# A bidirectional selective scan: the order of softplus, GpSimd inputs, skip products, warm-up and the last products

### What is the reference?

```python
xn = _layernorm(x)
# Mamba block, once forward and once on the reversed sequence
x, z = split(einsum('ed,bld->bel', in_proj_w, xn))        # 256 channels each
u = silu(causal_conv4(x) + conv_b)
x_dbl = einsum('bdl,kd->bkl', u, xproj_w)                 # 8 step inputs, B (16), C (16)
delta = softplus(dtproj_w @ x_dbl[:, :r] + dt_bias)
dA = exp(delta * A); dBx = delta * Bm * u                 # 16 states per channel
h[l] = dA[l] * h[l-1] + dBx[l]
y = (sum_n h * Cm + Dp * u) * silu(z)
mamba = out_proj_w @ (y_forward + y_backward)
# linear layer: Hadamard, 4-bit rounding of the activations, ternary weights
ffn = quantise(xn @ H) @ ternary(weight).T
out = x + mamba + ffn
```

### What was edited?

Five things are moved or altered. ScalarE issues softplus_log after the first half of slot 3's decays and not before. GpSimd issues the inputs of q = 3 in slot 4, after the first product of that slot, and not in slot 3; in d=1 the scales follow them. TensorE issues the skip product of h = 1 of d = 0 in slot 3 and not in slot 2, and the sums of slot 0 and 1 now each open their bank of y, with their own wait on y_read. VectorE makes its last product ahead of gate_y of half 0. The warm-up has 32 matmuls and not 16.

```diff
@@ ScalarE, unit @@
                 for s in range(SLOTS):
-                    if s == 3 and nxt:
-                        softplus_log(V)
                     decays(b, d, s, 0)
...
                     if s == 3:
+                        if nxt:
+                            softplus_log(V)
                         inputs_t(d, U, 2, 2)
@@ VectorE, end @@
             batches(dve, body)
-            gate_y(NB - 1, 0)
             dve.wait_ge(scan_done, NJ * PER_B * NB)
             nc.vector.tensor_tensor(hst[RING - 1][:, 2:NJ, :], hst[RING - 1][:, 2:NJ, :], c_rep[1][:, NQ - 1:NQ, :].broadcast_to([P, 2, L]), ALU.mult).then_inc(last_prod, 1)
+            gate_y(NB - 1, 0)
             gate_y(NB - 1, 1)
@@ GpSimd, unit @@
-                    if s == 3:
-                        if nxt:
-                            make_du(e, V)
+                    if s == 3 and nxt:
+                        make_du(e, V)
+                    if s == 4:
+                        if d == 1:
+                            max_known(b)
                         inputs_free(U, 3)
                         inputs_t(d, 3)
-                    if s == 4 and d == 1:
-                        max_known(b)
-                        scales(b)
+                        if d == 1:
+                            scales(b)
@@ TensorE @@
-            def skip_products(b, d):
+            def skip_products(b, d, hs):
...
-                for h in range(NH):
-                    if d == 0 and h == 1:
-                        wait(pe, y_read, 2 * b)
-                    mm(y[:, h, :], skip[:, d, h, :], u[d][:, h, step], start=d == 0 and h == 1, stop=False, skip_group_check=True)
+                for h in hs:
+                    mm(y[:, h, :], skip[:, d, h, :], u[d][:, h, step], start=False, stop=False, skip_group_check=True)
...
-                if s == 0 and d == 0:
-                    wait(pe, y_read, 2 * b - 1)
+                if q == 0 and d == 0:
+                    wait(pe, y_read, 2 * b - 1 + h)
...
-                             start=d == 0 and s == 0, stop=d == 1 and q == NQ - 1, skip_group_check=True)
+                             start=d == 0 and q == 0, stop=d == 1 and q == NQ - 1, skip_group_check=True)
...
-            warm(16)
+            warm(32)
...
                     if s == 2:
-                        skip_products(b, d)
+                        skip_products(b, d, (0,) if d == 0 else (0, 1))
...
                         if d == 0:
                             z_proj(b, 0, delta_ready, V + 1)
+                            skip_products(b, d, (1,))
```

### What did one profiled run look like?

The page is one execution under the profiler, slowest core; times in us unless marked ns, Lnnn a source line. Parts: engine busy times, 40 slices in busy tenths (PEclk is TensorE's granted clock), DMA queues, the critical chain, the costliest instruction groups (busy, mean ns, idle before and its releaser), DMA issues.

```text
span 857.1 us, 12046 instructions
## 1 busy us (share of the span) xinstructions
PE 741.5 (87%) x3921; PEld 374.1 (44%) x3921; DVE 796.5 (93%) x855; ACT 778.0 (91%) x1436; POOL 728.5 (85%) x355
## 2 busy tenths in 40 slices
PE   7868979889898889989899798979989888997895
PEld 4434344353543436444453435435354443634262
DVE  4859899999999899998999989999999989999997
ACT  3699998999989999999999999899999999999880
POOL 0277989798998989899798989979899898989996
PEclk9968999999999999999999999999999999999799
DMA  6537035080532608043170703507072250806200
GB/s 189 144 59 169 19 92 119 4 185 4 145 76 66 123 4 197 28 123 62 51 175 4 177 12 96 126 32 157 3 169 57 82 104 10 201 5 142 43 14 25
DMA packets 55118, 74.81 MB, mean 87 GB/s; under 512 B 6784, under 2 KB 23568, under 8 KB 55056
## 3 DMA queue, kind: packets, MB, share of 16 engines
q1 hardware_dynamic: 54624, 73.79, 36.7%
q10 hardware_dynamic: 432, 0.26, 0.1%
HBM read 62.49 MB, written 11.53 MB: 86 GB/s over the span
## 4 chain that ended last, share of the span: by engine, by line
ACT 32%; PE 25%; POOL 15%; DVE 14%; issue 13%; DMA 0%; DVEq 0%; ACTq 0%; POOLq 0%
ACT da L433 13%; DVE hst L627 11%; POOL hst L752 10%; PE pb L868 9%; ACT dbx_t L420 7%; PE b_ps L942 5%; PE y L986 4%; PE b_ps L963 3%; PE pb L889 2%; POOL dbx_t L762 2%; POOL t_log L768 2%; ACT t_exp L344 1%; ACT L433 1%; ACT t_exp L365 1%; ACT L398 1%
## 5 line engine op out<-in xcount | busy, mean ns | idle before, releaser
L752 POOL TENSOR_TENSOR hst<-hst,c_rep 128x1024 f32<-128x1024 f32 x255 | 597.4, 2369 | 83.2 <-DVE hst L627 68.6
L627 DVE TENSOR_TENSOR_SCAN hst<-da,b_ps 128x512 f32<-128x512 f32 x512 | 581.5, 1198 | 21.4 <-issue 14.8
L433 ACT ACTIVATE da<-rep,neg_a 128x511 f32<-128x511 f32 x504 | 330.7, 709 | 5.4 <-DVE hst L627 5.2
L963 PE MATMUL b_ps<-ident,dbx_t 128*128 128x128 f32 x1536 | 234.3, 288 | 67.2 <-DVE hst L627 64.3
L963 PEld LDWEIGHTS b_ps<-ident,dbx_t 128*128 128x128 f32 x1536 | 173.4, 145 | 197.6 <-DVE hst L627 125.9
L420 ACT ACTIVATE dbx_t<-du_t,b_t 128x256 f32<-128x256 f32 x576 | 248.4, 496 | 2.4 <-PE b_ps L963 1.7
L986 PE MATMUL y<-hst,sum_sel 128*32 128x512 f32 x1024 | 142.1, 628 | 22.4 <-POOL hst L752 22.4
L868 PE MATMUL pb<-xnt,conv_wt 128*128 128x512 f32 x240 | 110.7, 604 | 6.2 <-ACT du_t L403 5.5
L762 POOL TENSOR_TENSOR dbx_t<-du_t,b_t 128x1024 f32<-128x1024 f32 x48 | 91.6, 1908 | 7.6 <-ACT du_t L403 7.6
L942 PE MATMUL b_ps<-t_log,spread_sel 32*128 32x512 f32 x256 | 88.6, 669 | 1.6 <-DVE hst L627 0.3
L616 DVE TENSOR_TENSOR b_ps<-b_ps,b_rep 128x1024 f32<-128x1024 f32 x64 | 77.8, 1217 | 3.4 <-PE b_ps L942 2.2
(11 more groups left out here) (135 smaller groups left out, 582.1 us busy)
## 6 DMA issues: line engine op xcount, KB each, us to landing
rep<-d_scr SPq DMA_DIRECT2D x128, 256.0 KB, 9.1
c_rep<-bc_scr SPq DMA_DIRECT2D x64, 256.0 KB, 5.0
d_scr<-t_pos SPq DMA_DIRECT2D x16, 512.0 KB, 3.0
b_rep<-bc_scr SPq DMA_DIRECT2D x64, 64.0 KB, 2.6
x_ln<-x SPq DMA_DIRECT2D x8, 256.0 KB, 3.2
x_res<-x SPq DMA_DIRECT2D x8, 256.0 KB, 2.8
out<-x_res SPq DMA_DIRECT2D x8, 256.0 KB, 8.5
rep<-x SPq DMA_DIRECT2D x7, 256.0 KB, 4.6
```

The costliest lines, as they stand in the source:

```text
L433: nc.scalar.activation(da[s % 2][:, j, 1:L], rep[d][h][:, j, 1:L], ACT.Exp, scale=neg_a[:, d, h, j, q:q + 1]).then_inc(decay_done, 1)
L627: nc.vector.tensor_tensor_scan(hst[s % RING][:, j, :], da[s % 2][:, j, :], b_ps[:, j, :], 0.0, ALU.mult, ALU.add).then_inc(scan_done, 1)
L752: nc.gpsimd.tensor_tensor(hst[s % RING][:, two, :], hst[s % RING][:, two, :], c_rep[d][:, q:q + 1, :].broadcast_to([P, 2, L]), ALU.mult).t ...
L963: ins = tr(b_ps[:, j, P * c:P * (c + 1)], dbx_t[(NX * d + q - 1) % 2][:, c, NJ * h + j, :, :].rearrange("p r e -> p (r e)"), ident[:, :])
```

### How fast was the old version?

| | |
|---|---|
| median of three runs | 859.9 us (858.93 to 861.38) |
| the profiled execution | 858.93 us, of which span 857.1 us |
| VectorE busy | 796.5 us, 93% |
| ScalarE busy | 778.0 us, 91% |
| TensorE busy | 741.5 us, 87%; mean granted clock 0.967 |
| GpSimd busy | 728.5 us, 85% |
| DMA engines | 36.7% of 16 engines' span on the main queue |
| scans, L627 | 512, 1198 ns each |
| products with C, L752 | 255, 2369 ns each |
| skip products, L972 | 64 pieces, 593 ns mean; four pieces in a row take 1.88 us |

### Faster or slower?

The kernel now needs 2.9% more time.

| | before | after |
|---|---|---|
| median of four runs | 859.41 us (858.32 to 861.38) | 884.53 us (882.79 to 886.7) |
| ratio, 95% interval | | 1.0291 (1.026 to 1.0322) |
| span of the profiled execution | 857.1 us | 885.2 us |
| TensorE's mean granted clock | 0.967 | 0.941 |

The kernel is slower, by 25.1 us. In later comparisons, on chips where the kernel before had a median of 863.4 to 863.7, the changed kernel took 881.6, ratio 1.0214 (1.0159 to 1.0268), 17.9 more. The forecast was 877.5, or 18.3 more.

What follows compares the result with a forecast made beforehand. No engine bounds alone; three stretches (VectorE, TensorE, ScalarE) hand over in a 101.2 us loop. Seven batches × 1.7 = 11.9, the last batch's d=0 0.9, warm-up 3.4 and end 2.1 give 18.3: 877.5 us, range 866 to 885.

Steps and rivals of the forecast that it cites:

- rival C: TensorE's longer gaps, some 2 us ahead of inputs(6,0), lower its clock more often: 5 to 11 us more, 882 to 888; chance 0.10.
- the forecast's own terms: Its bounds: 871 (1.0 per batch, 2.9, 0.5, 1.5) to 884 (2.3 per batch, 4, 0.9, 2.1).
- The log1p waits: VectorE's wait on t_log, after softplus_log moves behind decays (3,0): near 1.2 us in d=1, near 0.9 in d=0.
- The path through VectorE, GpSimd and the convs: In d=1 nothing absorbs the log1p delay: scans, GpSimd products, sum_states(4), conv and the sigmoid behind run 1.6 us late.
- The slack that it named: In d=0 TensorE's 0.74 us idle for du_t before the conv of half 1; delay exceeds it by 0.35 per batch.
- The period: One batch of the loop lasts 102.9 us in place of 101.2, 1.7 us more per batch.
- The skip product: Product for h=1 moved from slot 2 to slot 3 of d=0: taken as 0, at most 0.3 us per batch.
- GpSimd's move: q=3 inputs behind two products delay inputs(6,0): 0.1 us over the 1.6 in d=1, at most 0.2 in d=0.
- Warm-up: Prologue: 16 more matmuls at 0.11 us each delay the first conv by 3.4 us, bounds 2.9 and 6.1.
- The reading that there is no clock to win: Prologue conv: its 16 pieces took 7.11 us, 0.44 each, already the higher level of 2.4 GHz.
- The end: last_prod ahead of gate_y(7,0) is held until GpSimd is done: 2.1 us later, or 1.5 by its plain duration.
- B: The wait at log1p is absorbed and only GpSimd's order is paid, some 0.3 per batch: 866.5 us; chance 0.13.
- D: Loop closes through VectorE's 2.14 us wait late in d=0, which TensorE's freed work ends: 858.1, no change; chance 0.09.

### Why was the prediction right, and where it was off?

**Direction and size.** Slower, within 866 to 885, with a forecast of 877.5. The first comparison gave 884.5, at the upper end and already in rival C's 882 to 888. It also lies over the forecast's own terms, whose upper bounds add up to 882.0 and not to the 884 that is written there. The second gave 17.9 more than before on the same chip, where the forecast had 18.3. That agreement is partly luck: an ordinary batch costs less than forecast, the long batches and the end more.

**The log1p waits.** Forecast 1.2 and 0.9, measured 1.30 and 0.70 (the growth in d=1 is 1.13). The path through VectorE, GpSimd and the convs holds: in d=1 nothing absorbs the growth of the wait, as worked out, and all of its 1.13 comes back, alone and in the whole change. For d=0 the forecast had 0.35 per batch come back, and measured are 0.01 alone and 0.08 in the whole. The slack that it named is the right one, TensorE's 0.74 for du_t; but 0.70 and not 0.9 arrives there, and alone it fits in.

**The period.** Forecast 102.9, ordinary batches 102.7. Of the 1.5, 1.13 is ScalarE's move and 0.28 GpSimd's, both in d=1, and 0.08 comes in d=0. So d=1 brings 1.42 where the forecast had 1.35, and d=0 0.08 where it had 0.35. GpSimd's 0.28 takes the way that the forecast named, keep_dut, keep_xqt, the second du_transposed, but it had 0.1 there. The skip product was taken at 0 and nothing speaks against it, but the run of it alone leaves anything up to 4.5 us open.

**GpSimd's move is the mis-sized term.** The step said "That is 0.1 over the 1.6 that TensorE has anyway", and for d=0 "I leave at most 0.2 for that in the bound". It is worth 5.7 us of median in the whole, not 0.7. The step asked when du_transposed is needed in d=0, and not what TensorE does while it waits: it stands idle for 2.0 us in one piece, and in two to four of seven batches its clock is lower behind that. What runs slower then is no spare work but the transposes and sums ahead of the conv of half 0, behind which the conv of half 1 follows and closes the loop: 1.6 us. (The 0.9 more of a long batch in d=1 stands behind the gap that ScalarE's move made in slot 2.) Nor did the sum of separate parts allow for two edits that use the same slack: ScalarE's move had spent it. This is rival C's mechanism at the very gap that it named. C expected the conv itself to be hit in three of seven batches, for 5 to 11 us; the conv kept its 3.70, the work ahead of it was hit, and the 10.1 us of four long batches lie in its bounds. Its chance of 0.10 looks low in hindsight: a mean granted clock of 0.967 already said that the clock falls in this kernel.

**Warm-up.** Forecast 3.4, measured 3.75 at the conv and 3.3 in the median of the edit alone. The 32 added pieces took 4.15 together (10.22 less 6.07), 0.13 each and not 0.11. The reading that there is no clock to win holds: 7.11 both times.

**The end.** last_prod at some 2.3 us was forecast, 2.39 measured, gate_y later by 2.2 against 2.1. The rule of the Trainium skill, page "SBUF — State Buffer", section "Who interferes with whom", is that a VectorE instruction with two SBUF inputs and a GpSimd one that reads SBUF exclude each other. The traces agree with it: last_prod ended 1.07 to 1.08 us after GpSimd's product in the profiles of before, of the change and of the end alone, whether it had started 0.5 or 1.3 us ahead of that. A plain duration of 1.60 is ruled out. What the step left out is that the wait for gate_y leaves TensorE idle for 3.02 us, and the projection and sums behind it then run partly at the lower level: 1.6 us more in the change, 2.6 with the end alone.

**ScalarE and TensorE in d=1.** ScalarE's wait for du_t grew to 2.98, not 3.6; TensorE waits for dbx_t, as forecast. Its 1.1 us there cost the 0.28 above, the 2.0 in d=0 the slow work of the long batches.

**Rivals B and D.** B (866.5) needed the log1p wait to be absorbed; ScalarE's move alone costs 6.4 us, and the period 1.1 more. D needed VectorE's wait late in d=0 to end; it was 2.18 in an ordinary batch, untouched by what TensorE was freed of, and neither GpSimd's move alone nor the skip product's won anything.

**Open.** Why the same idleness of 2.0 us is followed by a lower clock in one batch and not in the next, and why the fall behind slot 2 of d=1 comes later in most of the long ones; how much of the 17.9 is clock over many runs. The five parts alone add up to 20.4 us (6.4, 3.4, 2.4, 3.3, 4.9) although two of them add 4.6 when together, so the singles hold some disturbed batches of their own.

### What carries over to other kernels?

An instruction moved behind others costs where its reader was already waiting, and the timeline's bracket ahead of the reader says so: 0.17 us of idleness means that every further tenth is paid, no bracket means slack, up to the point that the writer's end shows. Then follow the delay to the next bracket on its way, which may take it up: here 0.74 us took up 0.70. A move that leaves TensorE idle is not priced by the idle time alone: list what stands behind the gap on the path, price it with the lower clock (here 3.30 us of work took 4.92), and ask whether another edit has already spent the slack behind it. Where the times of a kernel spread by 1%, an edit of 3 us is read from the distance between two like instructions in quiet batches, and not from medians.

### What was unexpected of the hardware?

TensorE's clock falls behind idle stretches of 2.0 to 3.0 us in an engine that is busy 86% of the run, and not always: after the 2.02 us before 608.41 it stayed up, after the 2.04 before 192.47 it was 0.66 in mean for 5 us. In the run of the end alone it falls in slots 3 and 4 of d=1 (0.74 in mean from 528 to 532) though the longest idleness ahead, in slot 2, is 1.41 us. Two matmuls with zero weights on 32 rows per unit, which cut the idleness of slot 2 to 0.63 and 0.90 us, did not keep the clock up behind it. What a fall costs depends on where it lands: behind the 2.55 us of slot 2 of d=1 it costs 0.9 us when it comes in the second five microseconds, and none that shows in the first. Even the kernel before goes from 858.5 to 868.4 us on one chip, and in a kernel with the same loop the difference is seen in the profile as batches of 101.2 or 102.4 us, by the clock in slots 3 and 4 of d=1.
